# A decoder layer with RWKV mixing, cross-attention and a quantised FFN: phase 1 with 64x64 score tiles, a one-exponential WKV, context values once, power-op norms and new engine orders

### What is the reference?

```python
# x, ctx: [64, 64, 128] fp32; C = 128, 16 heads of 8 in the cross-attention
def rwkv(x):
    h = ln(x, ln1_w, ln1_b); hx = shift(h)              # shift: one step back in the sequence
    xk, xv, xr = (h * m + hx * (1 - m) for m in (tmk, tmv, tmr))
    k, v, sr = xk @ kw.T, xv @ vw.T, sigmoid(xr @ rw.T)
    # WKV, for every channel along the 64 steps, w = -exp(time_decay), u = time_first:
    #   p = max(pp, u + k); e1 = exp(pp - p); e2 = exp(u + k - p)
    #   out = (e1 * aa + e2 * v) / (e1 * bb + e2)
    #   p2 = max(pp + w, k); aa, bb = exp(pp + w - p2) * (aa, bb) + exp(k - p2) * (v, 1); pp = p2
    x = x + (sr * wkv(k, v)) @ ow.T
    h = ln(x, ln2_w, ln2_b); hx = shift(h)
    xk, xr = (h * m + hx * (1 - m) for m in (f_tmk, f_tmr))
    return x + sigmoid(xr @ f_rw.T) * (square(relu(xk @ f_kw.T)) @ f_vw.T)   # hidden width 512

x = layernorm(x + rwkv(x))
q, k, v = x @ wq.T + bq, ctx @ wk.T + bk, ctx @ wv.T + bv                    # split in 16 heads
x = layernorm(x + softmax(q k.T / sqrt(8)) v @ wo.T + bo)                   # per sequence of 64
x = layernorm(x + quantised_ffn(x))   # width 384; activations rounded by a maximum over all tokens
```

### What was edited?

The rows of queries and keys are ordered so that partitions 0 to 63 hold heads 0 to 7 and partitions 64 to 127 heads 8 to 15, within each half by dimension first; the weights and biases are permuted at the setup. Both score products then take 64 rows and write 64 columns, Qbd and Kbd have 8 blocks in place of 16, and each of 8 copies moves 16 partitions with a stride of 8. Scores and probabilities go by pairs of sequences, with both banks ST in one exponential of 128x1024. Context values are computed once for 128 tokens and copied by ScalarE to both halves of partitions. The WKV output takes one exponential, exp(min(u + k - pp, 40)), in place of two; 1/((1 + exp(-r)) * den) is exp(-(ln(1 + exp(-r)) + ln den)). The norm's 1/sqrt(var + eps) is a power operation on GpSimd in place of a ScalarE estimate with a refining step on GpSimd. The first norm and the norm after the cross-attention are applied by ScalarE, before by VectorE. The loop of turns is written out, and the orders of the engines' lists are new.

```diff
-        NEWTON = 5
+        ROOT = (3, 2, 2, 3, 3)
...
-        Qbd = carve(H * N).rearrange("p (h t) -> p h t", h=H)
-        Kbd = carve(H * N // 2, BF16).rearrange("p (h t) -> p h t", h=H)
+        HR = H // 2
+        ROWS = [slice(0, P // 2), slice(P // 2, P)]
+        Qbd = carve(HR * N).rearrange("p (h t) -> p h t", h=HR)
+        Kbd = carve(HR * N // 2, BF16).rearrange("p (h t) -> p h t", h=HR)
...
-            with engine.Fori(3, CH) as n:
-                turn(n, engine.snap(n - 1), engine.snap(n - 2), engine.snap(n + 1))
+            for n in range(3, CH):
+                turn(n, n - 1, n - 2, n + 1)
...
-                for h in range(H):
-                    sp.dma_start(Kbd[DH * h:DH * (h + 1), h, :], k_bf[DH * h:DH * (h + 1), :]).then_inc(s.kbd_in, 16)
+                for h in range(HR):
+                    sp.dma_start(Kbd[h:P:HR, h, :], k_bf[h:P:HR, :]).then_inc(s.kbd_in, 16)
...
-                after_last(sp, s.st_psum, n, 8)
+                after_last(sp, s.st_psum, n, 4)
                 sp.wait_ge(s.qT, n)
-                for h in range(H):
-                    sp.dma_start(Qbd[DH * h:DH * (h + 1), h, :], qT[DH * h:DH * (h + 1), :]).then_inc(s.qbd_in, 16)
+                for h in range(HR):
+                    sp.dma_start(Qbd[h:P:HR, h, :], qT[h:P:HR, :]).then_inc(s.qbd_in, 16)
 
...
-            def context_value(n, half):
-                bank, done = ((RD, s.va_psum), (RC, s.vb_psum))[half]
-                if half:
-                    pe.wait_ge(s.wkv, n)
-                else:
-                    pe.wait_ge(s.r2clip, n)
-                for q in range(4):
-                    seq = 4 * half + q
-                    for hp in range(2):
-                        last = mm(bank[T * hp:T * (hp + 1), C * q:C * (q + 1)],
-                                  ctxT[:, T * seq:T * (seq + 1)], wT[:, W_XV, :])
-                last.then_inc(done, 1)
+            def context_value(n):
+                pe.wait_ge(s.r2clip, n)
+                for t in range(NT):
+                    last = mm(RD[:, P * t:P * (t + 1)], ctxT[:, P * t:P * (t + 1)], wT[:, W_XV, :])
+                last.then_inc(s.v3_psum, 1)
 
             def transposed_x1(n):
...
-                    last = mm(ST[half][T * q:T * (q + 1), :], q_bf[:, T * seq:T * (seq + 1)],
-                              Kbd[:, 8 * half:8 * (half + 1), T * seq:T * (seq + 1)])
+                    last = mm(ST[half][T * q:T * (q + 1), :], q_bf[ROWS[half], T * seq:T * (seq + 1)],
+                              Kbd[ROWS[half], :, T * seq:T * (seq + 1)])
...
-            def scores(m, seq):
-
-                if seq == 0:
+            def scores(m, pair):
+
+                if pair == 0:
                     pe.wait_ge(s.nmax, 8 * m)
                     pe.wait_ge(s.nmT, m)
                     pe.wait_ge(s.kT, m)
-                    pe.wait_ge(s.qbd_in, 16 * H * m)
-                if seq >= 2:
-                    pe.wait_ge(s.probs, 8 * m + (seq - 9))
-                bank = ST[seq % 2]
-                for hp in range(2):
-                    mm(bank[T * hp:T * (hp + 1), :], kT[:, T * seq:T * (seq + 1)],
-                       Qbd[:, hp:H:2, T * seq:T * (seq + 1)], True, False)
-                for j in range(NPAIR):
-                    last = mm(bank[:, T * j:T * (j + 1)], selT[:, 2 * j:2 * j + 2, :].rearrange("p a t -> p (a t)"),
-                              nmT[:, T * seq:T * (seq + 1)], False, True)
+                    pe.wait_ge(s.qbd_in, 16 * HR * m)
+                else:
+                    pe.wait_ge(s.probs, 4 * m + (pair - 4))
+                for q in range(2):
+                    now = slice(T * (2 * pair + q), T * (2 * pair + q + 1))
+                    for hp in range(2):
+                        for half in range(2):
+                            mm(ST[half][T * hp:T * (hp + 1), N // 2 * q:N // 2 * (q + 1)], kT[ROWS[half], now],
+                               Qbd[ROWS[half], hp:HR:2, now], q == 0, False)
+                for q in range(2):
+                    now = slice(T * (2 * pair + q), T * (2 * pair + q + 1))
+                    for j in range(NPAIR):
+                        half, jj = divmod(j, NPAIR // 2)
+                        at = N // 2 * q + T * jj
+                        last = mm(ST[half][:, at:at + T], selT[:, 2 * j:2 * j + 2, :].rearrange("p a t -> p (a t)"),
+                                  nmT[:, now], False, True)
                 last.then_inc(s.st_psum, 1)
 
...
+                run(context, k)
+                run(scores_by_query, m, 0)
                 run(normed2, k)
-                run(scores_by_query, m, 0)
                 run(scores_by_query, m, 1)
-                run(context, k)
+                run(scores_by_query, m, 2)
                 run(normed1, n)
+                run(scores_by_query, m, 3)
                 run(context_key, k)
-                run(scores_by_query, m, 2)
-                run(scores_by_query, m, 3)
+                run(scores_by_query, m, 4)
                 run(hidden2, k, 0)
-                run(scores_by_query, m, 4)
+                run(scores_by_query, m, 5)
                 run(hidden2, k, 1)
-                run(scores_by_query, m, 5)
+                run(scores_by_query, m, 6)
                 run(key, n)
-                run(scores_by_query, m, 6)
+                run(scores_by_query, m, 7)
                 run(hidden2, k, 2)
-                run(scores_by_query, m, 7)
                 run(hidden2, k, 3)
+                run(maxima, m)
+                run(receptance, n)
+                run(scores, m, 0)
+                run(gate2, k)
                 run(value, n)
-                run(maxima, m)
-                run(gate2, k)
-                run(scores, m, 0)
                 run(scores, m, 1)
+                run(output2, k)
+                run(scores, m, 2)
                 run(values, m, 0)
-                run(scores, m, 2)
-                run(receptance, n)
-                run(scores, m, 3)
-                run(output2, k)
                 run(values, m, 1)
-                run(scores, m, 4)
-                run(scores, m, 5)
                 run(values, m, 2)
                 run(values, m, 3)
-                run(scores, m, 6)
-                run(scores, m, 7)
+                run(scores, m, 3)
                 run(values, m, 4)
                 run(output1, n)
+                run(sums, m)
                 run(values, m, 5)
                 run(values, m, 6)
                 run(values, m, 7)
-                run(sums, m)
-                run(context_value, k, 0)
-                run(context_value, k, 1)
+                run(context_value, k)
+                run(output3, m)
                 run(transposed_x1, k)
-                run(output3, m)
                 run(query, k)
 
...
-            def probabilities(m, seq):
-                act.wait_ge(s.st_psum, 8 * m + (seq - 7))
-                f(probs[:, seq, :], ST[seq % 2], ACT.Exp, scale=SCALE).then_inc(s.probs, 1)
+            def probabilities(m, pair):
+                if pair == 0:
+                    after_last(act, s.pv_psum, m)
+                    after_last(act, s.den_psum, m)
+                act.wait_ge(s.st_psum, 4 * m + (pair - 3))
+                f(probs[:, 2 * pair:2 * pair + 2, :].rearrange("p q (r x) -> p r q x", r=2),
+                  ps[:, 6:8, :].rearrange("p r (q x) -> p r q x", q=2), ACT.Exp, scale=SCALE).then_inc(s.probs, 1)
...
-            def past_share(n):
-                act.wait_ge(s.zclip, 2 * n - 1)
-                f(zmx, zmx, ACT.Exp, scale=-1.0).then_inc(s.e1, 1)
-
-            def new_share(n):
-                act.wait_ge(s.zclip, 2 * n)
-                f(zmn, zmn, ACT.Exp).then_inc(s.e2, 1)
+            def lead(n):
+                act.wait_ge(s.zclip, n)
+                f(leadT, leadT, ACT.Exp).then_inc(s.e, 1)
 
             def gate1(n):
                 act.wait_ge(s.rclip, n)
                 f(erT, erT, ACT.Exp, scale=-1.0).then_inc(s.er, 1)
 
+            def gate_log(n):
+                act.wait_ge(s.er, n)
+                f(erT, erT, ACT.Ln, bias=1.0).then_inc(s.lner, 1)
+
+            def denominator_log(n):
+                act.wait_ge(s.den, n)
+                f(lnd, denT, ACT.Ln).then_inc(s.lnd, 1)
+
             def reciprocal1(n):
-                act.wait_ge(s.den, 3 * n)
-                f(lnd, denT, ACT.Ln).then_inc(s.lnd, 1)
-                act.wait_ge(s.lnd, n)
+                act.wait_ge(s.lnsum, n)
                 f(lnd, lnd, ACT.Exp, scale=-1.0).then_inc(s.rc, 1)
 
 
...
+            def norm0(n):
+                act.wait_ge(ln[0].root, ROOT[0] * n)
+                after_last(act, s.h_psum, n)
+                for t in range(NT):
+                    last = f(toks(n1t)[:, t, :], x3_all[:, (n - 1) * NT + t, :], ACT.Identity,
+                             bias=shift[:, 0, t:t + 1], scale=rr[:, 0, t:t + 1])
+                last.then_inc(s.n1, 1)
+
+            def norm3(m):
```

(162 more changed lines are left out.)

138 lines of the change are left out of this document (57 added, 81 removed).

### What does the profiler show before the change?

The page is one execution under the profiler, slowest core; times in us unless marked ns, Lnnn a source line. Parts: engine busy times, 40 slices in busy tenths (PEclk is TensorE's granted clock), DMA queues, the critical chain, the costliest instruction groups (busy, mean ns, idle before and its releaser), DMA issues.

```text
span 593.4 us, 9755 instructions
## 1 busy us (share of the span) xinstructions
PE 418.8 (71%) x3417; PEld 226.6 (38%) x3417; DVE 407.4 (69%) x800; ACT 304.8 (51%) x484; POOL 192.9 (33%) x408
## 2 busy tenths in 40 slices
PE   0437489969988987987996996995939962000583
PEld 0224353633552552552552462552424420000573
DVE  7778838768758848857857766235046789989574
ACT  1144546554653652752653654543326799277373
POOL 6335352461271271273164144012000033000086
PEclk9956769997998997997998998998969997555697
DMA  4400000000000000000100000000000000000013
GB/s 133 141 1 2 25 11 15 23 11 11 23 7 14 24 4 14 26 1 17 27 0 18 9 21 18 11 3 18 2 2 0 0 0 0 0 0 1 1 54 89
DMA packets 16952, 11.49 MB, mean 19 GB/s; under 512 B 2575, under 2 KB 14878, under 8 KB 16926
## 3 DMA queue, kind: packets, MB, share of 16 engines
q1 hardware_dynamic: 16926, 11.16, 7.5%
HBM read 5.91 MB, written 2.10 MB: 13 GB/s over the span
## 4 chain that ended last, share of the span: by engine, by line
PE 52%; DVE 23%; ACT 9%; issue 7%; SPq 3%; POOL 3%; DMA 2%; DVEq 0%; POOLq 0%; ACTq 0%
PE ps L496 50%; DVE mx L1620 6%; DVE x_all L1354 3%; ACT work L829 3%; DVE arena L1626 3%; ACT arena L829 2%; DVE lnst L1332 2%; DMA x_all<-in_x 2%; SPq L474 2%; ACT x3T_all L829 1%; PE ps L551 1%; DVE arena L1631 1%; ACT lnv L829 1%; DVE nm L1501 1%; DVE mv L1338 1%
## 5 line engine op out<-in xcount | busy, mean ns | idle before, releaser
L829 ACT ACTIVATE arena<-ps 128x512 f32<-128x512 f32 (+3 forms) x161 | 101.7, 633 | 135.0 <-PE ps L496 124.3
L496 PE MATMUL ps<-x3T_all,wT 128*128 128x512 f32 x160 | 90.4, 696 | 8.6 <-ACT arena L829 6.3
L496 PE MATMUL ps<-arena,work 128*64 128x512 f32 x256 | 70.3, 627 | 1.3 <-DMA arena<-work 1.3
L1620 DVE TENSOR_REDUCE mx<-arena 128x1 f32<-128x1536 f32 x32 | 55.3, 1745 | 10.1 <-ACT arena L829 10.1
L829 ACT ACTIVATE work<-arena,qi 128x1536 int16<-128x1536 f32 x32 | 48.8, 1564 | 23.5 <-DVE qi L1608 13.0
L1501 DVE TENSOR_REDUCE nm<-ps 128x8 bf16<-128x512 f32 x64 | 42.2, 686 | 25.9 <-PE ps L496 25.6
L1144 POOL TENSOR_TENSOR negm<-mv,newton_c 128x4 f32<-128x4 f32 x40 | 11.4, 285 | 131.1 <-DVE mv L1338 130.6
L496 PEld LDWEIGHTS ps<-x3T_all,wT 128*128 128x128 f32 x160 | 30.9, 213 | 46.0 <-issue 29.2
L496 PE MATMUL ps<-arena,q_bf 128*64 128x512 bf16 x128 | 28.8, 476 | 26.2 <-DVE nm L1501 24.9
L496 PE MATMUL ps<-diag,ones_sq 128*128 128x128 f32 x10 | 3.4, 440 | 55.3 <-DVE diag L1586 55.3
L1176 POOL TENSOR_TENSOR trio<-arena 128x512 f32<-128x512 f32 x8 | 14.7, 1833 | 85.1 <-DVE arena L1389 85.1
(11 more groups left out here) (157 smaller groups left out, 873.2 us busy)
## 6 DMA issues: line engine op xcount, KB each, us to landing
work<-in_ctx SPq DMA_DIRECT2D x8, 256.0 KB, 2.8
arena<-k_bf SPq DMA_DIRECT2D x128, 8.0 KB
arena<-work SPq DMA_DIRECT2D x128, 16.0 KB
out_dram<-x_tok SPq DMA_DIRECT2D x4, 256.0 KB, 2.3
out_dram<-n2t SPq DMA_DIRECT2D x4, 256.0 KB, 2.3
x_all<-in_x SPq DMA_DIRECT2D x1, 256.0 KB, 3.0
arena<-in_L_attn_f_kw SPq DMA_DIRECT2D x1, 256.0 KB, 2.7
arena<-in_L_attn_f_vw SPq DMA_DIRECT2D x1, 256.0 KB, 2.9
```

The source lines that it names most:

```text
L496: return pe.matmul(o, lhsT, rhs, start=start, stop=stop, skip_group_check=True)
L829: return nc.scalar.activation(o, i, func, bias=bias, scale=scale)
L1620: v.tensor_reduce(mx[:, k, n - 1:n], hidden_of(buf, n), AX.X, ALU.max, apply_absolute_value=True).then_inc(done, 1)
```

### How long did it take before?

| | before |
|---|---|
| median of three runs | 594.91 us |
| profiled execution, its own time | 595.32 us |
| its span | 593.4 us |
| mean granted TensorE clock | 0.859 |
| PE busy | 418.8 us (71%) |
| DVE busy | 407.4 us (69%) |
| ACT busy | 304.8 us (51%) |
| POOL busy | 192.9 us (33%) |
| chain that ended last, by engine | PE 52%, DVE 23%, ACT 9%, issue 7% |
| instructions in the trace | 9755 |

### Faster or slower?

New time over old: 0.925, so faster.

The changed kernel takes 554.61 us (median of four runs, 547.44 to 559.16) against 593.85 us before (592.53 to 596.74): 0.925 of the time, 95% interval 0.919 to 0.931. Every ratio in this document leaves out the executions that lie over 1.5% above the fastest of the same kernel, here two of the changed kernel's four (555.72 and 559.16 us) and further down six of the ten with the score tiles alone, while the medians keep them. The ratio stands for 44 us, where the medians differ by 39. The profiled execution took 547.44 us, the lowest of the four, and its span is 48 us shorter. The four runs differ in the clock granted to TensorE: 0.847 in the profiled one, 0.833, 0.83 and 0.822 in the others.

A forecast was written before the change was run, and what follows sets the result against it. TensorE's work was taken to set 33 us of a 46.7 us turn, a tail the rest. Turns fall to about 38 us: six bring 52 us, the remainder some 10, 595 - 62 = 533; predicted 532 us, 508 to 560.

The forecast's parts named there:

- The score tiles: Score matmuls on TensorE in phase 1: 8.6 us a turn, halved if four 64x64 tiles run side by side, 4.3 us less.
- The WKV chain should not take over.: VectorE in phase 1: it loses a clip and a 128x512 product, so its long WKV chain comes sooner; no size given.
- 1 us of waiting for both banks: ScalarE's wide exponential in each turn needs both score banks: about 1 us of waiting comes back.
- The stretch ahead of the tail: First 33 us of a turn, set by TensorE: scores 4.3 us less, context values about 1 less, waiting about 1 more.
- The tail: Remaining 13 us of a turn, small steps: the norm's 6.3 us leaves VectorE's order, 2 us stay, over 4 us less.
- The reason given for the slow norm: Norm in the tail on VectorE: near 1 us for each of four applications, with indices from registers.
- Filling, draining and phase 2: Filling and draining turns and the simpler norms of phase 2, outside the six full turns: some 10 us less together.
- The rival: Row tiles not side by side, slow GpSimd power, TensorE and ScalarE alternating, 4 x 2.5 us a turn: 605 us; slower 0.03.

### Why the prediction had the direction right and the sum too large

**The cause.** The kernel gained 7.5% (ratio 0.925, about 44 us), and no single part of the change did it. Three parts carry it, and each was put back alone in the changed kernel: with the norms on VectorE again it took 571.62 us (ratio 0.960, 21 us lost), with the two-exponential WKV 566.65 us (0.951, 15 us lost), with score tiles of 128 rows 565.55 us (0.949, 14 us lost). The three losses add up to 8.5 points, as much as the whole gain within the noise. Put alone into the kernel before with its loop written out, the score tiles brought 1.8 points (0.5 by the medians) and the norms, with their power operation, 1.8 points, half of what applying them on ScalarE is worth among the others. So the norms gain from the other parts; for the tiles (1.8 against 2.4 points) the intervals overlap. The norms are the largest part: they stood between the statistics and the next turn's first score maximum, and VectorE needed 4.2 us there for four applications that ScalarE does in 1.66 us. The new orders of the engines and the context values were not tried by themselves. The written-out loop by itself gave nothing that can be measured (ratio 0.9985, 0.994 to 1.003).

**The clock.** Part of what each step is worth came through the clock granted to TensorE. Over six full turns its same 2,346 instructions were busy for 213.3 us in the changed kernel (clock 0.93), 220.8 us with the two-exponential WKV (0.90) and 222.4 us with the norms on VectorE (0.87). So of the 15.3 us that the six turns took more with the WKV back, 7.6 are the clock's, and of the 23.6 us with the norms back 9.1. The rest is idle time of TensorE and comes with the longer chain of waits, 1.6 and 2.5 us longer in a turn. The prediction had no term for the clock. Why it fell further in these runs stays open.

**The score tiles.** The prediction took 17.3 us of score matmuls in two turns and halved them. That held: 8.8 us. What failed was that the saved TensorE time would come off the turn in full. With 128-row tiles put back, six turns took 12.6 us more, 2.1 us each, though the matmuls took 3.4 us each more. Of the 8 us that are missing, 6.5 went to the clock, which was lower with the narrow tiles (0.93 against 0.96), and 1.5 to idle time of TensorE. With the tiles alone in the old kernel TensorE's busy time fell by 18.2 us over six turns, and its idle time rose by 13.4 us.

**"The WKV chain should not take over."** This step of the mechanism failed. Once TensorE had less to do, the chain went from TensorE to VectorE and ScalarE for 15 of the 38.6 us of a turn, because both score banks now wait for one exponential of 128x1024, and the second and third of these stand behind WKV steps in ScalarE's list. The prediction allowed 1 us of waiting for both banks. With the score tiles alone in the old kernel the chain left TensorE at the same place, where it had stayed on TensorE before. In the changed kernel TensorE was busy for 14.63 of those 15 us, so the two lists nearly balance and the take-over cost only 0.3 us of waiting there. With the tiles alone it cost more: the idle time over six turns was 46.8 instead of 33.4 us, and the lighter WKV is one of the parts that took this back. The stretch ahead of the tail came out as forecast, 29.1 us where the terms (33.8 less 4.3 and 1, plus 1) give 29.5, but not by these terms alone: the tiles brought 2.1 us of turn instead of 4.3, and the lighter WKV, which the prediction gave no time of its own, 1.6 us of chain. That the stretch fits is in part luck.

**The tail.** It was to lose over 4 us of its 12.9; it lost 3.4. Of the 6.3 us between the start of the norm's small steps and the next maximum the prediction left 2. They are 4.0 us (278.53 to 282.52): 0.35 us of small steps, 0.96 us for the power operation, 0.21 us for the shift, 1.66 us on ScalarE, 0.69 us for the chunk's maximum. So 2.3 us were saved there and not over 4. The power operation is no gain in length over the four small steps that it replaced (266.85 to 267.90, 1.05 us): all of GpSimd's steps take 1.6 us before and after. ScalarE's logarithm and exponential, which it also replaced, had ended at 265.97 us and were not waited for. What shrank is the application on ScalarE (1.66 instead of 3.82 us) and, by 0.9 us, the way from the end of the statistics to GpSimd's first step (265.33 to 266.30 before, 278.45 to 278.53 now), because the narrowing of the queries no longer stands before it in GpSimd's list.

**The reason given for the slow norm.** The norm after the cross-attention took VectorE near 1 us for each 128x128 application, and the prediction put that down to indices from registers. With the loop written out the median stayed at 1074 ns. The norm is slow beside GpSimd's operations on 128x512 elements: in the tail that was read each of its four instructions ended 0.08 us after one of them, and for the last chunk, where GpSimd stands idle, the same instructions took 340 ns each. Moving it to ScalarE cured it for this reason, not for the one given.

**The sum.** A full turn was forecast at 38 us and took 38.6 to 39.9 us after a first one of 41.0, so six turns gave 43.2 us where 52 were counted. The tail's missing 0.6 us a turn are 3.7 us of the difference, and 4.7 us are what three turns took above 38.6 us, each at a lower clock (0.89 and twice 0.91, instead of 0.96). This split is an estimate from the lengths of the six turns. Filling, draining and phase 2 were to give 10 us, for which the prediction showed no working, and gave 4.7: 1.1 before the first full turn, 2.6 in the two draining turns, 1.0 in phase 2. That makes the 47.9 us of the profiled pair. The ratio stands for 44 us and the medians for 39, because the other three executions of the changed kernel took 6 to 12 us longer than the profiled one, each at a lower granted clock (0.822 to 0.833 against 0.847). The predicted 532 us was 23 us low, and 554.6 us lies within the range of 508 to 560 us. The terms that were sized wrong are thus the tail, the 10 us outside the full turns, and the clock, which was put at nothing.

**The rival.** The way to 605 us, a figure that the prediction did not work out, needed row tiles that do not run side by side, a slow power operation and TensorE and ScalarE taking turns. The first did not happen. The power operation is slow for its size. TensorE and ScalarE do take turns where nothing fills the gap, but only for 0.3 us in a full turn.

### What carries over to other kernels?

When an engine that holds half of the chain gets less work, look at what the next list would be before the saving is counted: here 18 us of TensorE's busy time taken out alone gave 5 us in the profiled turns, and the same tiles made 12.6 us of difference there once the lists of VectorE and ScalarE were shorter too. Before a difference between two runs is given to a step, compare the busy time of a list of instructions that both have: where it differs, as 213.3 and 222.4 us here, the clock has a share. An operation that is slow in one place and fast in another, on the same shape, has a neighbour: look at the timeline for what runs beside it before blaming its addressing. A step that closes a loop between two stages (statistics, norm, maximum, next product) is paid in full in every turn, even on an engine that is busy for only two thirds of the span.

### What did the runs show of the hardware that was not expected?

- The granted TensorE clock moves with the work. In the run with 128-row tiles three of six full turns took 40.21 us, and the others 42.35 to 43.07 us, with the same list of instructions; the head of a turn of 40.21 us had a clock of 1.00 and that of the turn of 42.95 us 0.68. A pair of fp32 matmuls with 512 moving columns took 1.12 us in the first, and 2.08 us in the head of the turn of 43.07 us, near the ratio of the two levels of 2.4 and 1.2 GHz. TensorE had idled three times for 0.8 to 1.4 us in the tail ahead of both, for the same times, so the idling just before does not tell them apart. Kernels with 64-row score tiles had the lower clock over six turns, 0.93 against 0.96 and 0.91 against 0.95. These pairs also differ in how long TensorE idled, so whether the tiles or the idling lower the clock stays open. What the clock costs does not: in four full turns with 64-row tiles the same 390 instructions kept TensorE busy for 33.1 us at a clock of 1.00, 34.6 us at 0.96, 35.9 us at 0.91 and 39.3 us at 0.84.
- GpSimd's power operation takes 1.01 us at the median (1.00 to 1.47) for 128x4 elements in the changed kernel, five times the 0.20 us of an addition or a product of the same shape.
- VectorE's fp32 norm of 128x128 went from 340 to between 755 and 1322 ns beside GpSimd's operations on 128x512 elements, each instruction ending 0.08 us after one of them. Beside the power operation on 128x4 elements, 1.1 us long, it kept to 342 ns. ScalarE's stayed between 477 and 494 ns.
